# Five PSUM banks between TensorE and its two readers: three for scores and two for key products, or two and three

## What was changed

One of the score banks becomes a key bank. Score tile i goes to bank i % 2 and waits for the row maximum of the tile two before; until now it went to bank i % 3 and waited for the one three before, with other distances at three of the sixteen positions of a unit. Key tile n goes to bank n % 3 and waits for the exponential of the tile three before instead of two. The expert stage's third hidden bank takes the new name.

```diff
-        score_bank = [... nc.psum_tensor(f"score_bank{i}", [P, SEQ], F32) ... for i in range(3)]
-        keyed_bank = [... nc.psum_tensor(f"keyed_bank{i}", [P, SEQ], F32) ... for i in range(2)]
+        score_bank = [... nc.psum_tensor(f"score_bank{i}", [P, SEQ], F32) ... for i in range(2)]
+        keyed_bank = [... nc.psum_tensor(f"keyed_bank{i}", [P, SEQ], F32) ... for i in range(3)]
...
-        hidden_bank = ((score_bank[0], score_bank[1]), (score_bank[2], keyed_bank[0]))
+        hidden_bank = ((score_bank[0], score_bank[1]), (keyed_bank[2], keyed_bank[0]))
...
         def score_place(i):
 
-            if i == 4 * UNIT_HEADS - 1:
-                return 1, 2
-            return i % 3, (4, 2, 4)[i] if i < 3 else 3
-
+            return i % 2, 2
+
+        def keyed_at(tile_no):
+
+            return keyed_bank[tile_no % 3]
...
-            wait(pe, s_exp, tile_no - 1)
-            nc.tensor.matmul(keyed_bank[i % 2][:], KS[0:FULL, par, head, t * P:(t + 1) * P],
+            wait(pe, s_exp, tile_no - 2)
+            nc.tensor.matmul(keyed_at(tile_no)[:], KS[0:FULL, par, head, t * P:(t + 1) * P],
...
-                nc.scalar.activation(probs[:, g % 2, j, c, :], keyed_bank[i % 2][:], ACT.Exp).then_inc(s_exp, 1)
+                nc.scalar.activation(probs[:, g % 2, j, c, :], keyed_at(16 * u + i)[:], ACT.Exp).then_inc(s_exp, 1)
```

More of the change, by code:

```diff
@@ L152, in build @@
         shift = sb("shift", [P, 3, TILES])
-        score_bank = [ctx.enter_context(nc.psum_tensor(f"score_bank{i}", [P, SEQ], F32)) for i in range(3)]
-        keyed_bank = [ctx.enter_context(nc.psum_tensor(f"keyed_bank{i}", [P, SEQ], F32)) for i in range(2)]
+        score_bank = [ctx.enter_context(nc.psum_tensor(f"score_bank{i}", [P, SEQ], F32)) for i in range(2)]
+        keyed_bank = [ctx.enter_context(nc.psum_tensor(f"keyed_bank{i}", [P, SEQ], F32)) for i in range(3)]
         value_bank = ctx.enter_context(nc.psum_tensor("value_bank", [P, SEQ], F32))
```

## The computation

```python
q, k, v = (rope(x @ Wq.T), rope(x @ Wk.T), x @ Wv.T)      # 16 heads of 16
scores = jnp.einsum('bhqd,bhkd->bhqk', q, k) / np.sqrt(HEAD_DIM)
weights = jax.nn.softmax(scores, axis=-1)
out = jnp.einsum('bhqk,bhkd->bhqd', weights, v)
...
x = x + _layernorm(attn(_layernorm(x)))
x = x + _layernorm(ffn(_layernorm(x)))    # each token by the expert of its highest score
```

## The kernel as it stood

| | before |
|---|---|
| median of 3 runs | 892.42 us (892.17 to 892.46) |
| profiled execution, own time | 894.16 us |
| profiled execution, span | 891.2 us |
| TensorE matmul busy | 807.7 us, 91% |
| VectorE busy | 585.8 us, 66% |
| ScalarE busy | 495.9 us, 56% |
| one row maximum, VectorE, x512 | 680 ns |
| one exponential, ScalarE, x512 | 599 ns |

### One profiled run, no edit

One profiled execution on the slowest core, in us unless ns is written; L12 is line 12 of the kernel. 1 busy time (PEld: TensorE's weight loads), 2 busy tenths in 40 slices (PEclk: granted clock), 3 DMA queues, 4 the chain that ended last, 5 costly groups with the idle time before them and its releaser, 6 DMA issues.

```text
span 891.2 us, 15352 instructions
## 1 busy us (share of the span) xinstructions
PE 807.7 (91%) x4714; PEld 468.7 (53%) x4715; DVE 585.8 (66%) x1483; ACT 495.9 (56%) x1141; POOL 341.7 (38%) x521
## 2 busy tenths in 40 slices
PE   4699999999999999999999983349999999999994
PEld 2233333434334334334333221249999999999993
DVE  1688878788788788788787813644555555555542
ACT  3256767767767777777777682214444444444441
POOL 2312214515326136045143142143555555555532
PEclk9789999999999999999999997559999999999997
DMA  3614123222232232341232363435565666666640
GB/s 101 136 44 113 38 79 89 97 72 72 97 89 55 96 99 56 103 117 58 64 105 73 139 240 119 166 104 193 211 215 213 224 219 227 216 225 216 217 132 0
DMA packets 62209, 114.25 MB, mean 128 GB/s; under 512 B 9727, under 2 KB 48387, under 8 KB 56003
## 3 DMA queue, kind: packets, MB, share of 16 engines
q1 hardware_dynamic: 56729, 98.75, 34.8%
q0 software_dynamic: 4992, 14.43, 4.4%
q10 hardware_dynamic: 432, 0.39, 0.2%
HBM read 75.39 MB, written 13.50 MB: 100 GB/s over the span
## 4 chain that ended last, share of the span: by engine, by line
PE 83%; DVE 5%; ACT 5%; DMA 2%; issue 2%; POOL 1%; SPq 1%; POOLq 0%; ACTq 0%; DVEq 0%
PE value_bank L500 14%; PE score_bank L674 12%; PE score_bank L486 12%; PE keyed_bank L493 11%; PE value_bank L683 7%; PE keyed_bank L683 7%; PE misc L441 6%; PE keyed_bank L674 4%; ACT store L843 3%; PE misc L450 3%; DVE row_max L1012 2%; PE misc L460 2%; PE misc L436 1%; PE misc L663 1%; PE misc L465 1%
## 5 line engine op out<-in xcount | busy, mean ns | idle before, releaser
L1012 DVE TENSOR_REDUCE row_max<-score_bank 128x1 f32<-128x512 f32 x512 | 334.8, 680 | 78.7 <-PE score_bank L486 75.6
L843 ACT ACTIVATE store<-keyed_bank 128x512 f32<-128x512 f32 x512 | 293.2, 599 | 146.6 <-PE keyed_bank L493 143.5
L486 PE MATMUL score_bank<-store 96*128 96x512 bf16 x512 | 199.2, 393 | 9.3 <-DVE row_max L1012 8.2
L493 PE MATMUL keyed_bank<-store 99*128 99x512 bf16 x512 | 195.0, 383 | 6.8 <-ACT store L843 5.3
L892 ACT ACTIVATE rows<-score_bank,values 128x128 f32<-128x128 f32 x236 | 67.4, 368 | 146.7 <-PE score_bank L674 146.7
L500 PE MATMUL value_bank<-store,values 128*32 128x512 f32 x1024 | 135.8, 604 | 0.1
L486 PEld LDWEIGHTS score_bank<-store 96*128 96x128 bf16 x512 | 49.7, 98 | 163.5 <-DVE row_max L1012 123.8
L674 PEld LDWEIGHTS score_bank<-attn,store 128*128 128x128 f32 x944 | 113.3, 195 | 1.9
L674 PE MATMUL score_bank<-attn,store 128*128 128x128 f32 x944 | 113.4, 278 | 0.0
L493 PEld LDWEIGHTS keyed_bank<-store 99*128 99x128 bf16 x512 | 49.6, 98 | 92.0 <-ACT store L843 63.5
L1303 POOL TENSOR_TENSOR parts<-rest,parts 128x512 bf16<-128x512 f32 x32 | 37.0, 1159 | 106.4 <-ACT parts L807 105.3
(11 more groups left out here) (127 smaller groups left out, 921.1 us busy)
## 6 DMA issues: line engine op xcount, KB each, us to landing
store<-w1t SPq DMA_DIRECT2D x39, 1024.0 KB, 4.8
store<-parts SPq DMA_DIRECT2D x189, 128.0 KB, 2.4
rows_dram<-rows SPq DMA_DIRECT2D x8, 1024.0 KB, 4.5
store<-w2t SPq DMA_DIRECT2D x8, 1024.0 KB, 6.9
values<-pack SPq DMA_DIRECT2D x39, 134.0 KB, 2.1
x_in<-x SPq DMA_DIRECT2D x8, 512.0 KB, 3.5
x_res<-x SPq DMA_DIRECT2D x8, 512.0 KB, 3.6
store<-max_parts SPq DMA_DIRECT2D x96, 4.0 KB, 1.7
```

Source lines behind the costliest of these rows:

```text
L486: nc.tensor.matmul(score_bank[bank][:], QS[0:STACK, par, head, t * P:(t + 1) * P], KS[0:STACK, par, head, :], start=True, stop=True).then_ ...
L493: nc.tensor.matmul(keyed_bank[i % 2][:], KS[0:FULL, par, head, t * P:(t + 1) * P], QS[0:FULL, par, head, :], start=True, stop=True).then_i ...
L843: nc.scalar.activation(probs[:, g % 2, j, c, :], keyed_bank[i % 2][:], ACT.Exp).then_inc(s_exp, 1)
L1012: nc.vector.reduce_max(row_max[:, k, i:i + 1], score_bank[score_place(i)[0]][:], AX).then_inc(s_rowmax, 1)
```

## Expected

TensorE, in program order, was taken to wait on VectorE's reductions and ScalarE's exponentials. 892.4 + 2.5 (six batches) + 3.0 (first and last batch) - 4.5 (behind the last score) = 893.4, rounded down to 893.0 us, range 888.5 to 897.5.

## On the chip

The edit cost 0.92% of the run time.

With three key banks and two score banks the kernel takes 900.32 us (median of 4 runs, 899.96 to 901.94), against 892.38 us (892.17 to 892.46) before it: a ratio of 1.0092, 95% interval 1.0076 to 1.0108. It is 7.9 us slower.

A forecast was written before the change was run, and what follows sets the result against it.

The forecast's parts named there:

- the loss in the first batch and the scores ahead of it: Start of the attention stage, where scores run ahead and VectorE is fullest: new score waits add an estimated 1.5 us.
- the gain behind the last score: End of the attention stage, only key products remain: the third key bank gives about 4.5 us back over eight groups.
- Mid-stage: Six batches: new score wait replaces key wait, 1.7 us more against 1.3 less per batch, about 2.5 us net in all.
- The scores of the last batch: Last batch's score products, with few jobs between them: waits for score banks add an estimated 1.5 us.
- near 2.3 us: Behind the last score: spacing of groups of four exponentials with a third key bank, against 2.88 us before.
- The alternative of 889 us: Whole attention stage: mid-stage costs nothing or gains, ends cost 1 us, tail gives 4.5 us; chance of faster 0.30.

## Afterwards

### Why the prediction missed: the first batch was sized at a third of its loss

The prediction was 893.0 us, within 888.5 to 897.5. Measured were 900.3 us, 7.9 us slower than before, outside the range. A change of +0.6 us was forecast, next to nothing, so that it had the right sign says little. The steps that failed are two terms of its sum: the loss in the first batch and the scores ahead of it, put at 1.5 us and measured at 4.7, and the gain behind the last score, put at 4.5 us and measured at 2.0. Each miss alone would have left the sum inside the range.

**The cause.** A score bank is free again only after the product, the delay until VectorE starts, and the whole row maximum of 680 ns. With two banks two tiles can't follow each other faster than one such round, and places where scores come closer together than that pay for it. The lost score bank costs about 11 us in all (the kernel with the same banks, but no more distance for the keys, stood at a ratio of 1.0127) and the third key bank gives back about 3 (1.0092). With each row maximum taken over half of its row, 418 ns instead of 680, the same change makes the kernel 4.1 us faster, 882.4 against 886.5 us. So the length of the row maximum decides the sign. It does so in the six full batches, which the change then makes 5.6 us shorter instead of 1.4 longer, and in the scores of the last batch, 0.6 us shorter instead of 1.7 longer. In the first batch and the scores ahead the change still costs 4.7 us (5.0 with the full maximum), since the kernel with three score banks got faster there as well: it is the round against the pace that counts, not the read by itself.

**Mid-stage: nearly right in the net.** The prediction held that in the six full batches the new score wait would stand where a key wait had stood, for a net 2.5 us. It was +1.4 us (376.90 to 378.26). Its two terms, 1.7 us lost and 1.3 won per batch, aren't confirmed one by one, as the two waits hide each other. A kernel with two score banks and the old key distance took 379.89 us there, 3.0 us lost and 1.6 won, or 0.5 and 0.3 per batch. With the short row maximum, where score waits are small, the change won at least 0.9 per batch.

**The first batch and the scores ahead of it: the step that failed.** "The first batch, where scores run ahead and VectorE is fullest" was to add 1.5 us. It added 4.7: 1.56 us up to the first key product (1.9 from the first row maximum on) and 3.16 us in the first batch. The place was named, but its size was set without counting. In the 24 scores ahead, where hardly anything but scores runs on TensorE, two tiles took 1.39 us instead of 1.20, and in the first half of the first batch five scores come to every four key products. Keeping three score banks through the first batch brought the ratio from 1.0092 to 1.0007, that is, nearly all of the net loss hangs on the first 96 of the 512 score tiles. VectorE's mean load doesn't show it: it was busy 85% of the first batch (51.78 of 61.14 us) and 82% of the six that follow (308.4 of 376.9). The spacing does: of the 3.16 us, 2.3 fall on the first half of the batch, where scores come at five to four (32.02 to 34.30 us), 0.9 on the second half.

**The scores of the last batch: right.** Predicted 1.5 us, measured 1.66 (26.36 to 28.02 us).

**The gain behind the last score: sized at twice its value.** Predicted 4.5 us, measured 2.0 (26.12 to 24.08 us). The group time of "near 2.3 us" was nearly right, 2.40 instead of 2.88, but 4.5 us is that saving carried to all eight groups, though some were said to be filled by other work of ScalarE. Counted from the first key product behind one sum of values to the first behind the next, the first seven groups took 3.69, 3.37, 3.03, 2.88, 3.70, 2.88 and 3.32 us before and 3.69, 2.40, 3.41, 2.40, 3.70, 2.40 and 2.84 after. In the first and the fifth TensorE waits for the output that ScalarE copies only behind the exponentials ahead of it, and they gained nothing; of the second one's gain the third gave 0.4 us back, since ScalarE still had its four normalisations between the exponentials there.

**What the sum leaves open.** The five stretches in which the change acts sum to +5.7 us by the traces, the medians say 7.9 with an interval of 6.8 to 9.6. Of the 7.3 us between forecast and measurement the first batch and its scores ahead are 3.2, the gain behind the last score 2.5, the six batches -1.1 and the scores of the last batch 0.2; rounding 893.4 down to 893.0, for which no reason was given, is 0.4. The other 2 us are in none of these stretches. In the profiled execution 1.8 us more were lost before the first score and 0.7 behind the last key product. A kernel with the same two score banks showed 27.22 us up to the first score, like the kernel before (27.26), so these 1.8 us were not shown to be the change's; another with two score banks showed 28.23. What sets this start wasn't tried.

**The alternative of 889 us.** It wanted the six batches to cost nothing, the ends only 1 us, and the tail to give 4.5 us. They cost 1.4 and 6.4 us, and the tail gave 2.0. Moving the bank only behind the last score, which takes the gain with hardly any of the loss, gave 0.9985, 1.3 us.

The Trainium skill's page "Perfetto Trace Analysis", section "Optimizing Tensor Performance", advises that independent matmul groups rotate through different PSUM banks so that ScalarE's and VectorE's reads overlap the next matmuls. This case's traces agree: one bank fewer under the 680 ns reader cost 3.0 us over the six batches, one more under the 599 ns reader gave 1.6 us. The Trainium skill's page "VectorE: DVE Perf Modes", in its section "The TRN2 errata", has a VectorE read from PSUM at 120 cycles plus the columns, divided by a speed-up taken as one here, at 0.96 GHz; an estimate by it is 658 ns for 512 columns and 392 ns for 256. The traces show 680 and 418 ns, and these decide.

### What to carry to other kernels

Before moving a buffer from one ring to another, work out the shortest round of each ring (product, delay to the reader, the read, release) and compare it with the closest spacing of tiles that the program asks for in each stretch, not with an engine's mean load. Look first at prologues and at stretches where one kind of tile runs ahead: there the slow reader has no slack, and here 96 of 512 score tiles carried nearly the whole net loss. A shorter reader doesn't help there if it speeds up the pace as much as the round. Waits of two rings in one program order hide each other, so a ring that shows hardly any idle time may still be the one that holds the pace: try it by making its reader shorter.

### What was not expected

- Halving VectorE's row maximum (680 to 418 ns) left the loss of the first batch and the scores ahead nearly as it was, 4.7 us instead of 5.0, though it turned the sign of the whole. That it would change nothing in the six batches of the kernel before had been expected, and it didn't: 376.90 us with either. Its gain there lies in the scores ahead (20.58 to 16.35 us), the first batch (61.14 to 57.68) and a little in the last (26.36 to 26.05).
- A third key bank in place of a score bank gained 5.6 us in the six batches with the short row maximum. With the long one the whole exchange lost 1.4 us there, and the key bank's own part was 1.6 us. One ring's gain depends on how much slack the other has.
- The scores ahead run at the lower of TensorE's two clocks, 1.2 GHz: the granted clock from the first row maximum to the first key product is 0.50 in both kernels. There 0.64 us pass from the start of a score product to its row maximum, mid-stage at full clock 0.43 us (324.25 to 324.68 above). The two-bank round is longest exactly where scores run alone.
- With three score banks and the short row maximum the granted clock rose to 0.98 some 6 us before the first key product, behind score products that left no gap. With two it stayed at 0.50. How much of the 4.7 us is the clock's wasn't separated. Before the rise the ten tiles from the fifth score on already took 4.27 us with three banks and 5.63 with two, so it isn't all.
